# Attention written without loops: VectorE adds pair sums to sums of four key tiles, and the division moves behind the stage

### Which function is being tuned?

```python
# x: (2, 1024, 512), ctx: (2, 2048, 512); 16 heads of 32 columns, so 32 (batch, head) pairs
def xattn(x_q, x_kv, w_q, w_kv, w_proj, w_rel):
    q = heads(x_q @ w_q); k, v = heads of (x_kv @ w_kv)
    logits = einsum('bhqd,bhkd->bhqk', q, k) * 32 ** -0.5
    logits += (arange(Tq)[:, None] - arange(Tk)[None, :]) * w_rel      # per head
    attn = softmax(logits, axis=-1)
    return einsum('bhqk,bhkd->bhqd', attn, v) merged @ w_proj
x = x + xattn(layernorm(x), ctx, ...)
x = x + ffn(layernorm(x), ...)    # product keys: 8 heads, top 8 of 128 x 128 experts, gathered rows
```

### What was edited?

VectorE adds GpSimd's two pair sums in place to a sum of four key tiles, and the ones product reads that: four a head where there were eight. The reciprocals go into a tensor `rinv` that lives until `mix`, where GpSimd multiplies as it gathers the heads instead of copying. VectorE transposes the output and the denominators in two instructions, the first straight into `ao`. All loops of `attend` become straight code for 32 heads. The store of the key positions in `project` is laid over 128 partitions of 16 elements instead of 16 of 128.

```diff
+        QUADS = STEPS // 4
+        QAHEAD = PC // 2
+        ADD_QUAD = {6: (0, 0), 10: (0, 1), 14: (0, 2), 2: (1, 3)}     # at step n: (heads back, quad)
-        SUMS = {0: [(1, 5), (1, 6)], 1: [(1, 7)], 3: [(0, 0)], 4: [(0, 1)], 5: [(0, 2)], 6: [(0, 3)], 7: [(0, 4)]}
+        SUMS = {1: [(1, 3)], 3: [(0, 0)], 5: [(0, 1)], 7: [(0, 2)]}
...
             def add_pair(j, m):                                        # GpSimd
                 pool.wait_ge(exp_done, j * STEPS + 2 * m + 4)
-                pool.wait_ge(sum_done, j * PAIRS + m + 1)
+                if m % 2 == 0:
+                    pool.wait_ge(sum_done, j * QUADS + m // 2 + 1)
                 pool.tensor_tensor(pc[m % PC][:], pf[2 * m % PB][:], pf[(2 * m + 1) % PB][:],
                                    ALU.add).then_inc(pair_made, 1)
...
             def sums(j, m):                                            # TensorE
-                pe.wait_ge(pair_made, j * PAIRS + m + 1 + PAHEAD)
+                pe.wait_ge(quad_made, j * QUADS + m + 1)
                 for s in range(QB):
-                    last = pe.matmul(into(1, s), ones[:], quarter(pc[m % PC], s),
-                                     start=False, stop=(m == PAIRS - 1))
+                    last = pe.matmul(into(1, s), ones[:], quarter(pc[2 * m % PC], s),
+                                     start=False, stop=(m == QUADS - 1))
                 last.then_inc(sum_done, 1)
...
-            for u in range(UNROLL):                                    # TensorE; the others alike
-                head(u, u, ring, first=True)
-            with pe.Fori(1, NTURN - 1) as r:
-                ring = Ring(r * TURN + (BEFORE + FIRST - TURN))
-                for u in range(UNROLL):
-                    head(r * UNROLL + u, u, ring)
-            ring = Ring(BEFORE + FIRST + (NTURN - 2) * TURN)
-            for u in range(UNROLL):
-                head(NHEAD - UNROLL + u, u, ring, last=True)
+            for j in range(NHEAD):
+                head(j, ring)
...
+            def add_quad(j, m):                                        # VectorE
+                vec.wait_ge(pair_made, j * PAIRS + 2 * m + 2 + PAHEAD)
+                vec.tensor_tensor(pc[2 * m % PC][:], pc[2 * m % PC][:], pc[(2 * m + 1) % PC][:],
+                                  ALU.add).then_inc(quad_made, 1)
             def take_output(j, chain):
-                wait_count(vec, ao_made, j)
-                chain.mark(vec.transpose(ot[:].rearrange("p s t c -> p (s t c)"), o_ps[:]))
+                chain.mark(vec.transpose(ao[:, j, :, :].rearrange("p q d -> p (q d)"), o_ps[:, 0:QW]))
+                chain.mark(vec.transpose(rt[j % 2][:].rearrange("p q d -> p (q d)"), o_ps[:, QW:2 * QW]))
                 chain.settle()
                 vec.sem_inc(out_taken, 1)
-                chain.link(vec.reciprocal(rsum[:], ot[:, 1, :, 0]))
-                vec.tensor_tensor(ao[:, bass.ds(j, 1), :, :].rearrange("p o q d -> p (o q) d"), ot[:, 0, :, :],
-                                  rsum[:].unsqueeze(2).to_broadcast([P, QT, DH]), ALU.mult).then_inc(ao_made, 1)
+                chain.mark(vec.reciprocal(rinv[:, j, :], rt[j % 2][:, :, 0]))
             def head(j, ring, chain):
                 for n in range(STEPS):
-                    if n == FINISH and not (first and u == 0):
+                    if n == FINISH and j:
                         take_output(j - 1, chain)
+                    if n in ADD_QUAD:
+                        back, m = ADD_QUAD[n]
+                        if j >= back:
+                            add_quad(j - back, m)
...
-                    pool.tensor_copy(at[s % 2][:].rearrange("p (h d) -> p h d", h=H),       # mix
-                                     src.rearrange("p h o d -> p h (o d)")).then_inc(at_made, 1)
+                    share = rinv[:, bass.ds((c // 2) * H, H), bass.ds((c & 1) * TPC + s, 1)]
+                    pool.tensor_tensor(at[s % 2][:].rearrange("p (h d) -> p h d", h=H),
+                                       src.rearrange("p h o d -> p h (o d)"),
+                                       share.to_broadcast([P, H, DH]), ALU.mult).then_inc(at_made, 1)
```

### Where does the old version spend its time?

How to read it: one execution, slowest core, us unless ns; L and a number is a source line. 1 busy time by engine, 2 the same in 40 slices (tenths; PEclk the granted TensorE clock), 3 DMA queues, 4 the chain that set the end, 5 groups by cost and what they waited for, 6 DMA issues and landing times. The chain is left out here.

```text
span 3046.3 us, 43715 instructions
## 1 busy us (share of the span) xinstructions
PE 2527.5 (83%) x12832; PEld 1422.1 (47%) x12832; DVE 1952.7 (64%) x5660; ACT 1079.3 (35%) x2153; POOL 1664.5 (55%) x1343
## 2 busy tenths in 40 slices
PE   8997999889898899979985787777777777777777
PEld 6884555555555555547762333333333333333332
DVE  4335777777676677533337767677677767766774
ACT  3221544445444445532222233233323323323322
POOL 1111666556565656710007776666676776667674
PEclk9996999999999999989997898888898888889889
DMA  6633111211211211032319999999999999999996
GB/s 208 184 124 94 38 44 34 49 33 35 48 33 34 49 33 33 2 136 108 117 70 364 409 410 406 407 381 397 378 409 383 395 400 387 396 381 395 397 408 272
DMA packets 204757, 676.38 MB, mean 222 GB/s; under 512 B 24424, under 2 KB 26056, under 8 KB 199304
## 3 DMA queue, kind: packets, MB, share of 16 engines
q0 software_dynamic: 147456, 536.94, 44.7%
q1 hardware_dynamic: 57120, 137.13, 14.8%
HBM read 623.07 MB, written 50.91 MB: 221 GB/s over the span
## 5 line engine op out<-in xcount | busy, mean ns | idle before, releaser
L1361 PE MATMUL ex_acc<-ex_ring,ex_diag 128*128 128x512 f32 x2048 | 1027.8, 662 | 354.2 <-ACT ex_diag L1413 354.2
L1336 POOL DMA_INDIRECT ex_ring<-table,ex_idx x1024 | 988.3, 965 | 443.9 <-issue 319.1
L1536 DVE CUSTOM_DVE_ANT_0 ex_ring<-ex_ring,ex_xn 128x512 f32<-128x512 f32 x1024 | 641.2, 688 | 378.7 <-DMA ex_ring<-table,ex_idx 324.7
L1361 PEld LDWEIGHTS ex_acc<-ex_ring,ex_diag 128*128 128x128 f32 x2048 | 427.3, 214 | 934.0 <-issue 552.2
L590 POOL TENSOR_TENSOR at_pc<-at_pf 128x1024 f32<-128x1024 f32 x256 | 609.8, 2382 | 424.5 <-ACT at_pf L755 424.4
L773 DVE TENSOR_REDUCE at_mpart<-at_m_ps 128x1 f32<-128x512 f32 x978 | 614.4, 683 | 265.8 <-PE at_m_ps L619 264.7
L755 ACT ACTIVATE at_pf<-at_s_ps 128x1024 f32<-128x1024 f32 x512 | 497.0, 1021 | 556.0 <-PE at_s_ps L647 553.4
L619 PE MATMUL at_m_ps<-at_ka,at_qa 100*128 100x512 f32 x978 | 386.9, 441 | 85.5 <-DVE at_mpart L773 65.0
L1413 ACT ACTIVATE ex_diag<-ex_ident,ex_coef 128x128 f32<-128x128 f32 x1024 | 313.1, 388 | 319.1 <-DVE ex_coef L1555 311.6
L647 PE MATMUL at_s_ps<-at_qa,at_ka 102*128 102x512 f32 x1024 | 326.1, 405 | 0.3 <-ACT at_pf L755 0.3
L668 PE MATMUL at_o_ps<-at_pf,at_vs 128*32 128x256 f32 x4096 | 280.4, 399 | 0.0
(11 more groups left out here) (134 smaller groups left out, 2257.5 us busy)
## 6 DMA issues: line engine op xcount, KB each, us to landing
at_ka<-ka_d SPq DMA_DIRECT2D x96, 256.0 KB
ex_ring<-table,ex_idx POOLq DMA_INDIRECT x1024, 7.3
at_qa<-qa_d SPq DMA_DIRECT2D x96, 128.0 KB
q_d<-mx_qs SPq DMA_DIRECT2D x12, 1024.0 KB, 4.0
ex_qt<-q_d SPq DMA_DIRECT2D x12, 1024.0 KB, 8.6
ao<-ctx_t SPq DMA_DIRECT2D x8, 1024.0 KB, 7.9
ka_d<-pj_hi SPq DMA_DIRECT2D x32, 256.0 KB, 2.9
ka_d<-pj_lo SPq DMA_DIRECT2D x32, 256.0 KB, 3.6
```

Source lines behind the costliest of these rows:

```text
L1336: pool.indirect_dma_start(ring[g % RG][:, k, :], None, table, bass.IndirectOffsetOnAxis(ap=idx[u][:, n:n + 1], axis=0),).then_inc(rows_in[ ...
L1361: last = pe.matmul(acc[u][:], diag[g % 2][k][:], ring[g % RG][:, k, D:EW], start=(g == 0 and k == 0), stop=(g == PH - 1 and k == TOPK - 1))
L1536: chain.mark(vec.tensor_tensor_reduce(down, down, xn[u][:], 1.0, 0.0, ALU.mult, ALU.add, hid[g % 2][:, k:k + 1]))
```

### How long did it take before?

| what | value |
|---|---|
| median of 3 runs | 3051.09 us (3047.03 to 3053.5) |
| profiled execution, its own time | 3048.42 us |
| profiled execution, span | 3046.3 us |
| mean granted TensorE clock | 0.913 |
| busy share of the span: PE, DVE, ACT, POOL | 83%, 64%, 35%, 55% |
| 300 to 500 us (attention), of 200 us: PE, DVE, ACT, POOL busy | 187.28, 149.50, 100.84, 127.43 us |
| 700 to 900 us (attention), of 200 us: PE, DVE, ACT, POOL busy | 182.91, 141.75, 95.17, 122.10 us |
| ones product (L676), instructions and busy time | 2048, 152.5 us |
| pair sums on GpSimd (L590), instructions and mean | 256, 2382 ns |

### What was expected?

VectorE was to become the attention stage's limit: 27 us of work plus 2 of bubbles and waits, 29 us a head, 2.5 less, 80 us in all. Predicted 2970 us, range 2915 to 3030.

### Did it help?

The kernel now needs 1.6% more time.

The changed kernel took 3097.4 us (median of 4 runs, 3095.84 to 3103.24) beside 3049.06 us for the kernel before on the same chip: a ratio of 1.0158, 95% interval 1.014 to 1.0176. It is 48 us slower, where 2970 us were forecast.

The account below looks back on a forecast made before the run.

Parts of the forecast that it names:

- loops (26 us): Attention stage: seven loop turns of 3.8 us, read from TensorE's issue gaps, would be removed, 26 us.
- the wait behind the division's multiply: Attention head: the 128x256 multiply seems to stand behind GpSimd's pair add; removing it and most of the wait saves up to 67 us.
- Half of the ones product, 76 us: TensorE in attention: 1,024 of 2,048 ones-product instructions at 74 ns go, 76 us.
- The adds' own time: VectorE in attention: four added adds of 128x1024 a head, each near 1.3 us, 5.2 us a head.
- 2 us a head for bubbles and waits: VectorE in attention: allowance for bubbles and late adds waiting behind GpSimd, on top of 27 us, making 29 us a head.
- 27 of VectorE's work: Attention head: reductions 19.8 us, adds 5.2 us and about 2 us of transposes and maxima come to 27 us on VectorE.
- The row read for the forecast, with 0.4 us to spare: Steady attention pattern: VectorE through at 437.62, GpSimd's next add at 438.01, so VectorE mostly gets in first by 0.4 us.
- The way to the slower side: Attention: VectorE stands behind GpSimd at all four adds, 36.6 us a head, near 3200 us; chance of slower 0.10.

### Why was the prediction wrong?

The main cause: VectorE's new adds, which read two tiles, did not run beside GpSimd's pair adds. Two of the four in each head come just after a pair add has begun and stand behind it (3.41 and 2.85 us instead of 1.22). Behind the worse of the two TensorE stands 2.54 us, and then runs for about 6 us at the low level of its clock. With the adds replaced by instructions of the same length that read one tile, at the same places (which leaves half of the pair sums out of the denominators), the kernel took 2920 us instead of 3097, in one run; with that one gap filled by useless matmuls, so that only the low clock went, it took 3034 us.

Point by point:

- *Where the gain would come from.* The forecast took loops (26 us) and the wait behind the division's multiply (up to 67 us) to be recoverable. That was right, and small: straight code alone took 3010.5 us, 38 us less than before, and straight code with the late division 2933.3 us, another 77 us less. Together 114 us (107 of them in the attention stage), where 93 were put down. The forecast took seven loop turns at 3.8 us; the trace has five such gaps, 18.8 us in all, but the heads across them took 36.8 to 37.4 us beside 30.7. With the late division TensorE is busy 199.02 of 200 us.
- *Half of the ones product, 76 us.* The forecast named this saving and then let VectorE set the length of a head, so it did not count on all of it. The instructions went, but hardly any of their time came back. With the one-tile stand-in for the adds, which has no conflict, the attention stage is 896.5 us, and 908.9 us without adds and with all eight ones products a head: 12 us. TensorE's waits for the reductions are 24.5 us of the rest (whole trace); where the remainder went is not shown.
- *The adds' own time.* An add that meets nobody takes 1.21 to 1.22 us; 1.3 was said.
- *The step that failed: 2 us a head for bubbles and waits.* The forecast put a head at 29 us: 27 of VectorE's work and these 2. It took 34.1 us. The work was not the miss: with the one-tile stand-in a head took 28.3 us. The forecast saw the conflict, and saw that the adds behind the output and behind the row maxima could be late by up to 2.4 us each, but it left room for less than one of them. Both were late in every head: the four adds of a head took 3.41, 1.22, 1.21 and 2.85 us, 3.8 us more than four free ones. The row read for the forecast, with 0.4 us to spare, was of another step; behind the row maxima of step 9, where the add of step 10 was to stand, the kernel before left 0.02 us (VectorE through at 461.48, GpSimd's add from 461.50; start us, us, engine, line):

```profile
461.31 0.17 DVE L793 SCALAR_TENSOR_TENSOR at_mx<-at_mrow,at_mx 128x8 fp32r<-128x8 f32 x1
...
461.50 2.39 POOL L590 TENSOR_TENSOR at_pc<-at_pf 128x1024 f32<-128x1024 f32 x1 [1.12 <-ACT at_pf L755]
```

Over the whole trace TensorE waits 119.4 us for the reductions in the changed kernel and 24.5 us with one-tile instructions: 95 us.
- *The step that was not there at all: TensorE's clock.* The forecast priced a wait at its own length. The 2.54 us wait was followed by the low level in every head, and the work behind it then took nearly twice as long: 65 us over the stage, by the kernel whose gap was filled. The 2.2 us wait of the kernel before left the clock at 1.00 in one head, read during the wait and behind it:

```profile
450.10:452.30 2.20, 0.01 (x1) 0.01 (x1) 2.20 (x3) 1.35 (x2) 2.20 (x3) 1.00 0.00 0
452.30:455.00 2.70, 2.70 (x35) 1.49 (x36) 1.72 (x3) 0.00 (x0) 2.13 (x1) 1.00 0.00 0
```

In these rows the first column is the stretch, and the third number from the end the granted clock. But it did not stay so in every head: with the loops written out and that wait kept (2.03 us there), the clock fell nine times in some 28 heads. So the cost was there in part before the change, and behind the longer wait every head paid it.
- *The way to the slower side* was named, as late adds four times a head and 3200 us. It came less far: late twice, plus the clock, 3097 us.

The sum as measured, in the length of the attention stage: 1015.7 us before, 31 less by straight code, 76 less by the late division, 12 less by four adds without a conflict and half of the ones product, 179 more by the conflict: 1075.6 us. Of the 179 us the low clock is 65, and the longer waits of TensorE are about 95; some 19 us are not placed.

With the second add alone moved one step up the kernel took 3026.2 us: that add was free then (1.22 us), but the multiply of 128x8 behind the row maxima now met the pair add, 1.48 us instead of 0.16. No kernel was run in which all four adds stand clear of the pair adds.

One thing stays open: `experts`, which the change does not touch, was 6 us shorter in all kernels with a straight attention stage (1436 to 1437 us beside 1442.6). It plays no part in the loss.

### What carries over to other kernels?

Before work is moved to VectorE beside a busy GpSimd, look at how many SBUF tiles the new instruction reads, and at what GpSimd runs at each of its places, the irregular ones first: a start 0.08 us too late cost 2.2 us here, nearly a whole pair add. One tile read is no safe mark either: a sum of one tile ran free, the small multiply of 128x8 did not. Price a wait of TensorE not by its length alone; look in the windows whether the clock after it is still high, in many heads and not in one, and remember that a gap filled with useless matmuls tells the two terms apart. Take a change of several parts apart: here two parts were worth 114 us, and the third cost 164.

### What did the runs show of the hardware?

Two instructions of VectorE met GpSimd's add and behaved differently. An add of two SBUF tiles that started 0.06 to 0.08 us after it took 3.41 to 3.43 us, its own 1.2 and the rest of the pair add; started before it, it took 1.22 us and GpSimd's two adds 5.48 us instead of about 4.8. A sum that reads one tile took 1.21 us beside the running pair add, which stayed at 2.40 us. The Trainium skill (SBUF — State Buffer, Who interferes with whom) says that a VectorE instruction with two SBUF inputs contends with a GpSimd instruction that reads SBUF, that the one that starts first holds the shared ports to its end, and that `tensor_reduce` never contends on trn2; the traces agree with all three, by these numbers. It also says there that `tensor_scalar` can contend, though it reads one tile; the multiply of 128x8, 1.48 us instead of 0.16 beside a pair add, agrees. The free sum differs from the add in its kind as well as in the tiles that it reads; the runs do not tell these two apart.

TensorE's clock went from 1.00 to 0.50 after it had stood 2.54 us, and was back near 1.00 about 6 us later, while it worked without a break; so in every head of the changed kernel. After waits of 2.0 to 2.2 us it did both: in the kernel before it stayed at 1.00 after one of 2.19 us, and with the loops written out it was 0.50 from 482.8 to 489.0 us after one of 2.03 us, and it fell nine times in some 28 heads with one such wait each. In the kernel with the moved add it was also low for a while (0.59 from 532.4 to 535.8 us), where the waits of the 15 us before were 1.31 us and less. So the longest single wait does not settle it.
